# ScalarE instead of VectorE copies the transposed edge tables from PSUM, and one small normalisation step stands later on VectorE

### Which function is being tuned?

```python
def reference(x, src, dst, edge_weight, W, gate_w, gate_b, w1, b1, w2, b2):
    support = layernorm(x) @ W                           # 12500 x 256
    msgs = support[dst] * edge_weight[:, None]           # 200000 x 256
    x = x + segment_sum(msgs, src, 12500)
    t = layernorm(x)
    probs = softmax(t @ gate_w + gate_b);  e = argmax(probs);  p = probs[e]
    pos = running count of tokens of expert e, minus 1;  kept = pos < C
    buf[e, pos] = t where kept
    y = relu(buf @ w1[e] + b1[e]) @ w2[e] + b2[e]
    return x + y[e, min(pos, C - 1)] * (p * kept)
```

### What does the change do?

The 13 copies leave DVE and go to ACT, ahead of its first square root, with the same operands and the same counts on the semaphore. `norm_scale(0, 0)` leaves its place behind the copies and stands on DVE behind the ranks, ahead of `count_rows(0)`.

```diff
             norm_stats(lambda j: xin[:, j, :], 0, s_var)
 
-            for c in range(TC):
-                dve.wait_ge(s_sel, c + 1)
-                nc.vector.tensor_copy(cols[:, :, c * P:(c + 1) * P],
-                                      ps[:, 1 + c % 2, 0:3 * P].rearrange("p (n e) -> p n e", n=3)).then_inc(s_selread, 1)
-            norm_scale(0, 0)
             dve.wait_ge(s_selread, 1 + TC)
...
+            norm_scale(0, 0)
             count_rows(0)
             place_buckets(0)
             take_step(0)
...
+            for c in range(TC):
+                act.wait_ge(s_sel, c + 1)
+                nc.scalar.activation(cols[:, :, c * P:(c + 1) * P],
+                                     ps[:, 1 + c % 2, 0:3 * P].rearrange("p (n e) -> p n e", n=3), ACT.Copy).then_inc(s_selread, 1)
             root(0, 0, s_var, s_sd)
```

### What did one profiled run look like?

One profiled execution on the slowest core, in us unless ns is written; L12 is line 12 of the kernel. 1 busy time (PEld: TensorE's weight loads), 2 busy tenths in 40 slices (PEclk: granted clock), 3 DMA queues, 4 the chain that ended last, 5 costly groups with the idle time before them and its releaser, 6 DMA issues.

```text
span 2862.1 us, 61675 instructions
## 1 busy us (share of the span) xinstructions
PE 2591.4 (91%) x18983; PEld 2305.8 (81%) x18984; DVE 2229.3 (78%) x6085; ACT 1078.2 (38%) x2261; POOL 1394.2 (49%) x1365
## 2 busy tenths in 40 slices
PE   2888887999999999799999999999996999999996
PEld 2677776888888888688888888888895878878885
DVE  7888887888888888588888988888554677766675
ACT  0454554666666666300000000000263544554453
POOL 1122223666666666655555555555276243332333
PEclk7899998999999999899999999999855999999998
DMA  4478786999999999998888887888743131220221
GB/s 123 173 267 306 269 319 256 355 359 356 359 357 356 354 362 356 344 373 293 266 267 265 268 264 263 269 262 268 243 165 109 44 113 47 75 79 27 79 76 40
DMA packets 277508, 674.24 MB, mean 236 GB/s; under 512 B 44619, under 2 KB 112860, under 8 KB 277327
## 3 DMA queue, kind: packets, MB, share of 16 engines
q0 software_dynamic: 145920, 469.77, 46.3%
q1 hardware_dynamic: 131407, 202.33, 20.6%
HBM read 351.44 MB, written 376.23 MB: 254 GB/s over the span
## 4 chain that ended last, share of the span: by engine, by line
PE 75%; ACT 9%; DVE 8%; issue 4%; DMA 2%; DVEq 1%; POOL 1%; SPq 0%; ACTq 0%; POOLq 0%
PE ps L1712 30%; PE ps L1680 14%; PE ps L1816 8%; PE ps L1803 6%; ACT msg L1418 5%; PE ps L1669 4%; PE ps L1596 3%; PE ps L1548 3%; PE ps L1765 2%; PE ps L1658 2%; PE ps L1749 1%; ACT h L1500 1%; DMA fin_rows<-buf 1%; ACT hT L1506 1%; PE ps L1639 1%
## 5 line engine op out<-in xcount | busy, mean ns | idle before, releaser
L1712 PE MATMUL ps<-msg 128*128 128x256 f32 x3920 | 848.6, 380 | 15.8 <-DVE msg L1103 15.8
L1712 PEld LDWEIGHTS ps<-msg 128*128 128x128 f32 x3920 | 746.3, 190 | 117.9 <-DVE msg L1103 16.0
L710 POOL DMA_INDIRECT msg<-bounce,take_ring x490 | 489.6, 999 | 356.9 <-issue 353.7
L692 POOL DMA_INDIRECT bounce<-msg,put x448 | 483.9, 1080 | 243.7 <-issue 124.4
L1680 PE MATMUL ps<-win,oht 128*128 128x256 f32 x3584 | 543.5, 294 | 48.5 <-ACT msg L1418 48.5
L1418 ACT ACTIVATE msg<-ps 128x512 f32<-128x512 f32 x896 | 487.4, 596 | 239.2 <-PE ps L1680 239.2
L1103 DVE TENSOR_SCALAR msg<-iota,codes,msg 128x128 f32<-128x128 f32 x1960 | 551.2, 355 | 18.0
L1680 PEld LDWEIGHTS ps<-win,oht 128*128 128x128 f32 x3584 | 458.3, 190 | 94.1 <-ACT msg L1418 85.8
L1066 DVE TENSOR_SCALAR oht<-ps,iota_p 128x512 fp32r<-128x512 f32 x448 | 305.4, 744 | 118.5 <-PE ps L1669 117.5
L1324 ACT ACTIVATE sd<-ve 128x7 f32<-128x7 f32 x28 | 6.0, 214 | 883.0 <-DVE ve L811 883.0
L1816 PE MATMUL ps<-w2p,hT 128*128 128x256 f32 x2304 | 297.3, 288 | 14.1 <-DVE hT L1277 13.9
(11 more groups left out here) (225 smaller groups left out, 3215.8 us busy)
## 6 DMA issues: line engine op xcount, KB each, us to landing
bounce<-zero SPq DMA_DIRECT2D x13, 3612.0 KB, 15.2
win<-support_dram SPq DMA_DIRECT2D x112, 256.0 KB, 6.0
support_dram<-sout SPq DMA_DIRECT2D x14, 1792.0 KB, 13.7
buf<-zero SPq DMA_DIRECT2D x13, 1280.0 KB, 18.0
fin_rows<-buf SPq DMA_DIRECT2D x32, 520.0 KB, 3.7
xin<-in_x_dram SPq DMA_DIRECT2D x13, 896.0 KB, 6.1
xr<-in_x_dram SPq DMA_DIRECT2D x13, 896.0 KB, 19.3
out_dram<-xr SPq DMA_DIRECT2D x13, 896.0 KB
```

The lines of the kernel that those rows point to most:

```text
L692: pool.indirect_dma_start(out=bounce, out_offset=bass.IndirectOffsetOnAxis(ap=put[:, k, r:r + 1], axis=0), in_=msg[:, k * PL + r, :], in_o ...
L710: pool.indirect_dma_start(out=msg[:, slot, :], out_offset=None, in_=bounce, in_offset=bass.IndirectOffsetOnAxis(ap=take_ring[:, i // GB, i ...
L1712: done = nc.tensor.matmul(ps[:, i % 2, 0:D], oh2(slot)[:, k, :], msg[:, slot, k * D:(k + 1) * D], start=j == 0 and k == 0, stop=j == BPL - ...
```

### What were the times without the change?

| | |
|---|---|
| median of three runs | 2864.91 us |
| lowest, highest | 2864.14, 2866.78 us |
| the profiled execution | 2864.28 us |
| its span | 2862.1 us |
| busy PE, DVE, ACT, POOL | 2591.4, 2229.3, 1078.2, 1394.2 us |
| shares of the chain that ended last | PE 75%, ACT 9%, DVE 8%, issue 4%, DMA 2% |

### What was predicted before the run?

The copy-transpose loop through DVE and PE, started late, was taken to bound the opening. First use 3.70 us earlier, less 0.35 for `norm_scale`, gave 3.35 us less: median 2861.6 us, range 2857.5 to 2866.5.

### Did it help?

The kernel needs nearly the same time, 0.16% less.

Over 20 runs each, the kernel after took 2860.55 us (median; 2855.31 to 2865.10) and the kernel before 2865.25 us (2863.90 to 2869.48). The ratio is 0.9984, with a 95% interval of 0.9978 to 0.9990: 4.6 us less, 2.9 to 6.3. The forecast was 3.35 us less and 2861.6 us. The interval excludes no change, so the gain is real, though it is under the 0.2% that I had called the least that a measurement can tell: over 20 runs the interval is 0.06% to either side.

What follows compares the result with a forecast made beforehand.

Steps and rivals of the forecast that it cites:

- Nothing but the loop and the late start bound these microseconds: Opening, DVE copies and PE transposes: the loop through both engines bounds, 1.55 us per two pieces, after a 3.5 us late start.
- The hand-over: Opening, from the end of a ScalarE copy to the next PE work: taken as 0.12 us, against 0.04 behind DVE.
- Ten slow pieces as before: Opening, PE's transposes: ten pieces at 421 ns each, three at 273 ns; first use of `cols` at 25.63 us.
- R1: Opening: slow transposes to the end, first use of `cols` at 26.35 us, 2.98 us earlier than before; chance 0.17.
- `norm_scale` at its new place, 0.35 us: DVE, between the last rank and `count_rows`: nothing of other engines hides it, so it adds 0.35 us.
- table load hidden: ScalarE behind the copies: second table load of 1.28 us costs nothing under 45 us of cover, 1.5 us without it.
- normalised block hidden: First normalised block, after the later `norm_scale`: costs nothing with 2.2 us or more of cover, at most 0.59 us without.
- The price of a late `xin`: Opening loads: only `xin` is late for its reader, taken as the same in both kernels, so no term for it.
- It lasts to the end: Behind the opening: the chain itself releases the work, so nothing at a fixed time takes back the 3.35 us.
- R2: Sweep: the earlier start brings more low-clock stretches; two more give +0.1 us, four more 2868.5 us; chance 0.12.
- R3: Sweep: the earlier start brings two low-clock stretches fewer, giving 2858.1 us; chance 0.12.
- R4: Entry to a later stage: a wait not shown in the trace takes the gain, no change, 2864.9 us; chance 0.06.

### Why was the prediction right or wrong, point by point?

- **Nothing but the loop and the late start bound these microseconds**: right. Four banks shortened it and longer copies lengthened it, and two pieces took 1.48 us where TensorE alone takes 1.28.
- **One copy on ScalarE, 0.49 us halfway between rows**: 491 ns measured.
- **The hand-over**: wrong in size. I took 0.12 us from a place where PE waits for counts; it is about 0.05 here (16.65 + 0.49 = 17.14 to 17.19). In six rounds that made 0.4 us.
- **Ten slow pieces as before**: this is the step that failed. I held the number of pieces fixed, as if the rate rose with pieces done. It was six whole ones and part of the seventh; at (1.48 - 1.13) / 2 = 0.18 us a piece, that made 0.6 us. Two of the ten had run ahead of the break of 3.4 us, and the work that preceded the rise began only behind it. The rest is chance: with the break it was six, nine or ten pieces, without it four to eight. From the forecast 25.63: + 0.15 for the later tables, - 0.4, - 0.6 gives 24.78; measured 24.74. R1, the slow rate for all 13 pieces, did not come: from the seventh piece on the rate was the fast one, and in the kernel after, too, only transposes ran before 0.42 became 0.27 us.
- **`norm_scale` at its new place, 0.35 us**: 0.36. The **table load hidden**: yes, it ended at 26.02 and its reader came at 71.5; its cover is worth 1.5 us, as forecast. The **normalised block hidden**: yes, with 2.1 us to ScalarE's `start_h`, where I had said 2.2, and 4.0 us to PE's use.
- **The price of a late `xin`**: missing from the sum, the second step that failed. I called its wait the same in both kernels. It is not: the kernel before pays 2.98 us for a delay of 3.32, the kernel after nothing beyond the scatter of the slow pieces. In the profiled execution of before the load came early (1.13 us behind the first transpose, mean 1.55), so a sum made against that execution left out some 0.4 us that the runs' medians hold. Opening 4.35 us and 0.4 agree with the 4.6 measured, but the interval, 2.9 to 6.3, is too wide to show it.
- **It lasts to the end**: in the mean, yes. Behind the opening the kernels without added matmuls took 2759.4 to 2765.5 us, in no order with the length of their openings.
- **R2 and R3, the sweep's clock**: the mechanism is there, but goes with no kernel. From the first count of rows to the last of the tables' casts (`pcol`), the kernel before took 460.6 - 76.1 = 384.5 us and the kernel after 454.5 - 71.9 = 382.6, so its profiled execution was lucky by 1.9 us; the messages and the FFN, 0.4 and 1.0 us longer, took most of it back. In the other kernels the sweep took 382.7 to 388.1. Its length goes with its granted clock: 382.6 and 382.7 us at 0.96, 384.3 to 385.5 at 0.95 (eleven executions), 388.1 at 0.94. **R4**, a wait that takes all back: not here, though the matmuls I added myself met one.

### What carries over to other kernels?

Where one engine has two jobs, and the second (emptying PSUM) holds up a third engine, the order of the jobs is a cost: give the emptying to an idle engine, and price the loop copy, hand-over, transposes, hand-over through a bank, not the engines' busy time; then look at how many banks it has. A sum made against one execution holds that execution's luck, so ask which late transfer would cost in one kernel and not in the other. And judge a trick that adds instructions by the median of the whole, since here its price, 2.6 to 4.6 us of FFN, lay some 2300 us further on.

### What did the runs show of the hardware that was not expected?

- Eight to twenty unused matmuls in the first 25 us of TensorE's program made the FFN, 2200 us later, longer: 659.5 to 661.5 us in five executions, against 653.5 to 657.4 in the nine without, with issue pauses of 13.5 to 17.1 us against 10.7 to 11.9.
- TensorE's transposes changed from 421 to 273 ns within a run of transposes: at 26.3 us after work unbroken from 20.5, and at 20.4 us after work nearly unbroken from 15.7, where the granted clock's first record, of 1.00, starts. With unused matmuls from 10.6 us on, they were fast from the first, even after a pause of 1.28 us. How many pieces were slow varied from four to eight over the seven executions without a break and without added matmuls ahead.
- A copy of 128x384 from PSUM is 491 ns on ScalarE and 557 on VectorE; back to back, ScalarE's start 0.37 us apart, and each then shows as longer, up to 632 ns for the last of 13.
- The load of the first `x` group, issued the same way in eleven of the kernels, let the statistics start from 1.03 to 3.15 us after the first transpose.
